# Moving PSUM evictions and two weight sums from VectorE to ScalarE in a state-space and ternary feed-forward kernel

## The chip, the cores and the metric

The kernel runs on one core of a Trainium2 chip. The metric is the device time of one execution in microseconds (us); three executions of the kernel before were timed, and one more was profiled. TensorE is called PE, VectorE DVE, ScalarE ACT, GpSimd POOL, and SyncE SP, as the profile does.

## The reference, cut to what matters

For B = 4 sequences of L = 256 tokens with E = 256 channels:

```
z  = layernorm(x)
xc = causal 4-tap depthwise convolution of (in_proj_w @ ctx) + conv_b ; u = silu(xc)
dt_lo, Bm, Cm = x_proj_w @ u ; delta = softplus(dt_proj_w @ dt_lo + dt_proj_b)
state[t] = state[t-1] * exp(delta[t] * A) + delta[t] * u[t] * Bm[t]      # 16 states for each channel
y  = (sum over the 16 states of state[t] * Cm[t] + D * u) * silu(z)
x2 = x + tanh(g_xattn) * y
h  = layernorm(x2)
gate, up = bitlinear(h, w_gate), bitlinear(h, w_up)                       # 256 -> 1024
out = x2 + tanh(g_ffn) * bitlinear(hadamard(silu(gate) * up), w_down)     # 1024 -> 256
bitlinear(v, w): v to 8-bit integers by its token's largest magnitude, in [-128, 127];
                 w to -1, 0, 1 by mean(|w|); product scaled back
```

## The kernel before, in words

A *round* k = 0 to 3 runs the 16 states of sequence k in 8 *steps* s, two states in each; step number g = 8k + s. Everything else is hung on these steps. In round k the kernel also works on the front of sequence k + 2 (convolution, projections, softplus, called `front`), on the token side of f = k - 1 (`new`: residual, second norm, quantization, gate and up), and on the last part of p = k - 2 (`old`: Hadamard, second quantization, down projection, result). A *tail* behind round 3 finishes sequences 2 and 3. Each engine has one list of instructions, written out by hand and executed in that order; semaphores tie the lists together. There is no planner. A wait therefore holds all that stands behind it in the same list.

One step of the recurrence:

- PE spreads rows of B over the partitions (`B_rows(m)`, L365, bank BC), four steps ahead. ACT copies them to SBUF (`copy_B(m)`, L732) and makes the decay factors by four exponentials (`decays(m)`, L742).
- POOL makes the drive, two halves of 128x512 each (`drives(m)`, L985), from that copy. It takes part in nothing that lies in PSUM.
- DVE scans (`scan(g)`, L1115, reads decay and drive in SBUF), and multiplies by the spread rows of C (`times_C(g)`, L1157, which PE makes with `C_rows(g)`, L378). PE transposes and adds up the products (`accumulate(g)`, L394).

In the order of DVE's list, step s of round k does the scan of g + 1 and then `times_C` of g.

The part around the change:

- Weights. Three sums of absolute values, 128x2048 each, on DVE: `weight_abs(0)` while the loads arrive, `weight_abs(1)` just ahead of round 0, `weight_abs(2)` in its step 0. When all three are there PE's `weight_sum` (round 0, step 2, ahead of `B_rows(6)` and `C_rows(3)`) adds over partitions, and DVE's `weight_means` (step 3) gives `winv`, on which POOL's three `weight_scale` wait. DVE rounds (`weight_round`), PE transposes (`weight_T`), DVE evicts (`weight_out`); these stay.
- In round 0 POOL's list is: drives 2, 3, 4, then `norm_z(0)` (L997), drives 5, `weight_scale(0)`, drives 6, `norm_z(1)`, `weight_scale(1)`, drives 7. ACT's `silu_z(0)` waits for `norm_z(0)`; PE's `gate_T(0)` waits for `silu_z(0)` and stands ahead of `C_rows(2)`; ACT's `high_pieces(1)` stands behind `silu_z(0)`, and DVE's `split(1)` in step 3 needs it.
- Tokens. PE transposes the quantized tokens (`tokens_T(f)`, step 3), the eviction `tokens_out(f)` writes qT (128x512 bf16), and PE's `gate(f, 0)` (step 4), `gate(f, 1)` and in round 1 `in_proj(3)` wait for it.
- Second quantization. DVE `absmax2`, ACT `quant_down`, DVE `round_down`, PE `q2_T(p, t)`, the eviction `q2_out(p, t)` to q2T (128x1024 bf16), PE `down(p, t)`, DVE `result(p, t)`. PE's `down(p, 0)` stands at the end of step 2, ahead of `tokens_T(f)`, `B_rows(g + 4)` and `C_rows(g + 1)` of step 3. PE's `down(p, 1)` stands at the start of step 6, ahead of `B_rows`, `up(f, 1)` and `C_rows(g + 1)`.

Both evictions also clamp from below at -128 (`ALU.max`).

Of the kernel before, what the change touches and what calls it, by code (L numbers as in the profile page):

```python
# [54 lines left out]
def gated_ssm_ffn(nc, x, ctx_1024, g_xattn, g_ffn, in_proj_w, conv_w, conv_b, x_proj_w, dt_proj_w, dt_proj_b,  # L55
                  A_log, D, w_gate, w_up, w_down, ident, hadamard, out):
    stack = ExitStack()
    with stack:
# [3 lines left out]
        def sem(name):  # L62
# [139 lines left out]
        dve_r2, act_xn, dve_ainv, act_xr = (sem(n) for n in ("dve_r2", "act_xn", "dve_ainv", "act_xr"))  # L202
        dve_stat2, act_r2, dve_q, pe_qT, dve_qT, pe_gate, pe_up, act_sg, dve_mul = (
            sem(n) for n in ("dve_stat2", "act_r2", "dve_q", "pe_qT", "dve_qT", "pe_gate", "pe_up", "act_sg", "dve_mul"))
        pool_fold, pe_tp, act_tp, pe_h, dve_sc, act_tq, dve_q2, pe_q2T, dve_q2T, pe_dn, dve_out = (
            sem(n) for n in ("pool_fold", "pe_tp", "act_tp", "pe_h", "dve_sc", "act_tq", "dve_q2", "pe_q2T", "dve_q2T",
                             "pe_dn", "dve_out"))
# [101 lines left out]
        def _(pe):  # L309
# [99 lines left out]
            def in_proj(n, halves=range(HALF)):  # L409

                if n == 1:
                    pe.wait_ge(act_setup, 4)
                    pe.wait_ge(dve_split, n)
                    pe.wait_ge(act_high0, n)
                    pe.wait_ge(act_dtlo, n)
                elif n == 2:
                    pass
                else:
                    pe.wait_ge(dve_qT, n - 2)
                for h in halves:  # L420
                    for d in range(DC):
                        last = nc.tensor.matmul(front_bank(n)[:, L * h + d:L * (h + 1)],
                                                inwT[:, DC - 1 - d, P * h:P * (h + 1)], ctxT[:, n, 0:L - d],
                                                start=(d == 0), stop=(d == DC - 1))
                if h == HALF - 1:
                    last.then_inc(pe_xin, 1)
# [53 lines left out]
            def gate(f, t):  # L480

                pe.wait_ge(dve_qT, f + 1)
# [12 lines left out]
                tokens_by(f, t, wgT, pe_gate)  # L495
# [55 lines left out]
            def q2_T(f, t):  # L551
                pe.wait_ge(dve_q2, LC * f + t + 1)
                if f < B - 2 and t == 0:
                    pe.wait_ge(act_tp, LC * f + 2)
                elif f < B - 2:
                    pe.wait_ge(dve_qT, f + 2)
                    if f + 4 < B:
                        pe.wait_ge(act_conv, f + 3)
                elif (f, t) == (B - 2, 0):
                    pe.wait_ge(dve_x2, B)  # L560
                elif (f, t) != (B - 1, 1):
                    pe.wait_ge(dve_out, LC * f + t)
                else:
                    pe.wait_ge(dve_qT, B)
                for a in range(NI):
# [4 lines left out]
            def down(f, t):  # L570
                pe.wait_ge(dve_q2T, LC * f + t + 1)
                for a in range(NI):
# [145 lines left out]
        def _(act):  # L718
# [172 lines left out]
            for m in range(1, AHEAD):  # L891
                copy_B(m)
                decays(m)
            for k in range(B):
                p, f, n = k - 2, k - 1, k + 2
                old, new, front = p >= 0, f >= 0, n < B
                for s in range(STEPS):
# [9 lines left out]
                    if s == 2:  # L907
# [3 lines left out]
                        if new:  # L911
                            scale_tokens(f)
                    if s == 3:
                        if old:
                            quant_down(p, 1)
                    if s == 7:
                        if front:
# [16 lines left out]
                    if s == 3:  # L934
                        if k == 0:
                            softplus(1)
                        if front:
                            conv_out(n)
# [154 lines left out]
        def _(dve):  # L1093
# [133 lines left out]

            def tokens_out(f):
                dve.wait_ge(pe_qT, f + 1)
                nc.vector.tensor_scalar(qT[:], X.bitcast(BF16)[:, 0:HALF * L].rearrange("p (h l) -> p h l", h=HALF),  # L1230
                                        -QB, None, ALU.max).then_inc(dve_qT, 1)

            def gate_times_up(f, t):
# [21 lines left out]
            def q2_out(f, t):  # L1255
                dve.wait_ge(pe_q2T, LC * f + t + 1)
                nc.vector.tensor_scalar(q2T[:, t], q2_bank(f, t).bitcast(BF16).rearrange("p (a c) -> p a c", a=NI),  # L1257
                                        -QB, None, ALU.max).then_inc(dve_q2T, 1)

# [56 lines left out]
            for k in range(DC):  # L1316
                for h in range(HALF):
                    last = nc.vector.tensor_scalar(inwk[:, k, h], inw[:, h], cw[:, h, k:k + 1], None, ALU.mult)
                if k % 2 == 1:
# [14 lines left out]
                                           op0=ALU.mult, op1=ALU.mult).then_inc(dve_r1, 1)  # L1334
            weight_abs(1)
            for k in range(B):
                p, f, n = k - 2, k - 1, k + 2
                old, new, front = p >= 0, f >= 0, n < B
                for s in range(STEPS):
# [7 lines left out]
                    if s == 4:  # L1347
                        if old:
                            round_down(p, 1)
                    if s == 6:  # L1350
                        if old:
                            q2_out(p, 1)
                    if g + 1 < B * STEPS:
# [12 lines left out]
                    if s == 3:  # L1366
# [4 lines left out]
                        if old:  # L1371
                            q2_out(p, 0)
                            absmax2(p, 1)
# [21 lines left out]
                    if s == 0:  # L1395
                        if new:
                            residual(f)
                        if k == 0:
                            weight_abs(2)
                    if s == 1:  # L1400
                        if old:
                            absmax2(p, 0)
                    if s == 3:
                        if new:
                            tokens_out(f)
                    if s == 4:
# [20 lines left out]
            round_down(p, 0)  # L1427
            tokens_out(f)
            absmax2(p, 1)
            q2_out(p, 0)  # L1430
            gate_times_up(f, 0)
# [4 lines left out]
            fold_last(1, dve, nc.vector, slice(0, DVE_COLS), dve_fold)  # L1436
            q2_out(p, 1)
            absmax2(f, 0)
            result(p, 1)
            round_down(f, 0)  # L1440
            absmax2(f, 1)
            q2_out(f, 0)
            round_down(f, 1)
            q2_out(f, 1)
            result(f, 0)
# [36 lines left out]
```

## Time and profile before

| | us |
|---|---|
| median of three runs | 283.89 |
| the three runs | 280.01, 283.89, 284.46 |
| the profiled execution | 282.87 |
| its span, first to last instruction | 280.7 |
| busy: DVE | 235.6 (84%) |
| busy: POOL | 194.4 (69%) |
| busy: PE | 186.5 (66%) |
| busy: ACT | 163.5 (58%) |

The span is the profiled execution's time less 2.2 us that lie around it. Busy time counts no waits. The mean granted clock of PE was 0.805 of full speed. "x2" behind an instruction in a timeline row means that two of a kind were merged; what stands in brackets is the idle time in front of it and what ended it, and "issue" there is a wait that the profile puts down to nothing.

### The profile page before, as it was taken

The numbers are of one execution on the slowest core, as the hardware profiler recorded it, in microseconds if no ns is written. First come the engines' busy times: TensorE is split into PE (matmuls) and PEld (weight loads), VectorE is DVE, ScalarE is ACT, GpSimd is POOL, SyncE is SP. The second block draws the span as 40 slices with busy tenths as digits, with TensorE's granted clock in tenths as the row PEclk, the third lists the DMA queues.
The fourth block names the chain that finished last, engine by engine and source line by source line (L and its number), as shares of the span: only waits on it lengthen the run. The fifth ranks groups of instructions, "written<-read, shape, count | busy, mean of one in ns | idle before, by whom it ended". The sixth has DMA issues, their size and how long they took to land. (4 is left out here: it accounts for less than half of the span.)

```text
span 280.7 us, 3113 instructions
## 1 busy us (share of the span) xinstructions
PE 186.5 (66%) x982; PEld 145.5 (52%) x988; DVE 235.6 (84%) x320; ACT 163.5 (58%) x286; POOL 194.4 (69%) x137
## 2 busy tenths in 40 slices
PE   4477665770865668686794939468678495695683
PEld 2344345560654457455593827357566275572662
DVE  4389999989989999478979996986999996558974
ACT  1487959922943993897089586834474541624131
POOL 1100794697997389999999999999996609305700
PEclk9999959596578556975579797955978889979599
DMA  2990000000000000000000000000000000000001
GB/s 57 290 358 15 2 0 2 0 0 0 0 2 1 0 0 0 4 0 0 1 0 0 2 0 21 0 19 1 0 0 2 20 0 21 0 0 0 19 21 37
DMA packets 8145, 6.29 MB, mean 22 GB/s; under 512 B 2202, under 2 KB 7874, under 8 KB 8130
## 3 DMA queue, kind: packets, MB, share of 16 engines
q1 hardware_dynamic: 7154, 6.02, 6.6%
q10 hardware_dynamic: 976, 0.09, 0.3%
q8 instruction: 8, 0.13, 0.2%
q14 instruction: 7, 0.06, 0.1%
HBM read 5.05 MB, written 1.05 MB: 22 GB/s over the span
## 5 line engine op out<-in xcount | busy, mean ns | idle before, releaser
L985 POOL TENSOR_TENSOR drive<-du,Bs 128x512 f32<-128x512 f32 x60 | 105.5, 1783 | 35.5 <-ACT Bs L732 34.1
L1115 DVE TENSOR_TENSOR_SCAN state<-decay,drive 128x1024 f32<-128x1024 f32 x32 | 87.8, 2744 | 15.7 <-issue 13.3
L742 ACT ACTIVATE decay<-delta,zero_c,aneg 128x255 f32<-128x255 f32 x128 | 66.4, 593 | 9.9 <-DVE delta L1139 9.9
L394 PE MATMUL PY<-id,prod 128*128 128x128 f32 x256 | 48.1, 351 | 1.4 <-DVE prod L1157 1.4
L394 PEld LDWEIGHTS PY<-id,prod 128*128 128x128 f32 x256 | 43.1, 188 | 2.8 <-DVE prod L1157 1.6
L1157 DVE TENSOR_TENSOR prod<-state,BC 128x1024 f32<-128x1024 f32 x32 | 38.5, 1202 | 0.1
L378 PE MATMUL BC<-bc,sel 96*128 96x256 bf16 x64 | 16.1, 345 | 27.2 <-DVE prod L1157 27.2
L837 ACT COPY hT<-GP 128x1024 f32<-128x1024 f32 x8 | 8.1, 1007 | 36.5 <-PE GP L521 36.5
L378 PEld LDWEIGHTS BC<-bc,sel 96*128 96x128 bf16 x64 | 6.0, 110 | 36.1 <-issue 34.2
L732 ACT COPY Bs<-BC 128x512 f32<-128x512 f32 x32 | 18.4, 576 | 9.4 <-PE BC L365 9.3
L1011 POOL TENSOR_TENSOR wnat<-wnat 128x512 f32<-128x512 f32 x12 | 23.2, 1931 | 0.0
L543 PE MATMUL UP<-wnat,hT 128*128 128x256 f32 x80 | 21.5, 429 | 1.1 <-ACT hT L837 1.1
L1010 POOL TENSOR_TENSOR wnat<-wnat 128x512 f32<-128x512 f32 x12 | 15.4, 1282 | 8.4 <-DVE wnat L1237 8.3
L365 PE MATMUL BC<-bc,sel 96*128 96x256 bf16 x64 | 15.5, 333 | 7.2 <-ACT Bs L732 6.9
L543 PEld LDWEIGHTS UP<-wnat,hT 128*128 128x128 f32 x80 | 17.3, 222 | 4.0 <-ACT hT L837 1.3
L505 PE MATMUL GP<-wT,qT 128*128 128x512 bf16 x28 | 8.7, 434 | 9.9 <-DVE ot L1265 7.2
L274 POOL TENSOR_TENSOR wnat<-wnat 128x160 f32<-128x160 f32 x6 | 4.1, 684 | 16.1 <-DVE wnat L1237 15.8
L521 PE MATMUL GP<-id,wnat 128*128 128x128 f32 x64 | 11.6, 343 | 4.4 <-POOL wnat L275 3.2
L843 ACT ACTIVATE ctxs<-UP,magic_c,sc 128x1024 f32<-128x1024 f32 x6 | 7.2, 1199 | 10.4 <-DVE sc L1247 10.4
L597 PE MATMUL UP<-id,wq 128*128 128x128 bf16 x48 | 5.0, 265 | 12.1 <-DVE wq L1282 8.9
L365 PEld LDWEIGHTS BC<-bc,sel 96*128 96x128 bf16 x64 | 6.3, 114 | 12.9 <-issue 10.4
L521 PEld LDWEIGHTS GP<-id,wnat 128*128 128x128 f32 x64 | 9.9, 181 | 5.7 <-DVE wnat L275 3.5
(185 smaller groups left out, 388.9 us busy)
## 6 DMA issues: line engine op xcount, KB each, us to landing
wnat<-in_L_ffn_w_gate_dram SPq DMA_DIRECT2D x1, 1024.0 KB, 9.9
xs<-in_x_dram SPq DMA_DIRECT2D x1, 1024.0 KB, 12.3
wnat<-in_L_ffn_w_up_dram SPq DMA_DIRECT2D x1, 1024.0 KB, 12.4
wnat<-in_L_ffn_w_down_dram SPq DMA_DIRECT2D x1, 1024.0 KB, 11.3
out_dram<-ot SPq DMA_DIRECT2D x8, 128.0 KB, 1.7
ctxs<-in_ctx_dram SPq DMA_DIRECT2D x1, 384.0 KB, 7.4
ctxs<-in_ctx_dram SPq DMA_DIRECT2D x1, 128.0 KB, 2.7
inw<-n_L_xattn_in_proj_w_dram SPq DMA_DIRECT2D x1, 128.0 KB, 2.7
```

Source lines behind the costliest of these rows:

```text
L365: last = nc.tensor.matmul(PB[:, L * n:L * (n + 1)], row_pick(NB * j + n), bc3[:, b, :], start=True, stop=True)
L378: last = nc.tensor.matmul(PC[:, L * n:L * (n + 1)], row_pick(DS + NB * j + n), bc3[:, b, :], start=True, stop=True)
L394: last = nc.tensor.matmul(PY[:, E * c + P * h:E * c + P * (h + 1)], prod[:, g % RING, h, n, P * c:P * (c + 1)], id32[:], is_transpose=True ...
L521: last = nc.tensor.transpose(GP[:, P * a:P * (a + 1)], src[:, t, P * a:P * (a + 1)], id32[:])
L543: last = nc.tensor.matmul(dst[:, E * (a // 2):E * (a // 2 + 1)], hT[:, t, a, :], had2[:, a % 2].rearrange("p i c -> p (i c)"), start=(a % ...
L732: nc.scalar.copy(Bs[:, m % RING], PB.rearrange("p (n l) -> p n l", n=NB)).then_inc(act_B, 1)
L742: last = nc.scalar.activation(decay[:, m % RING, h, n, 1:L], delta[:, b % 2, h, 1:L], ACT.Exp, bias=zero_c[:], scale=aneg[:, h, NB * j + n ...
L985: last = nc.gpsimd.tensor_tensor(drive[:, m % RING, h], du[:, b % 2, h, :].unsqueeze(1).to_broadcast([P, NB, L]), Bs[:, m % RING], ALU.mult)
L1010: nc.gpsimd.tensor_tensor(dst[:, :, 0, :], src[:, :, 0, :], src[:, :, 1, :], ALU.add)
L1011: nc.gpsimd.tensor_tensor(dst[:, :, 1, :], src[:, :, 0, :], src[:, :, 1, :], ALU.subtract).then_inc(done, 1)
L1115: nc.vector.tensor_tensor_scan(state[:, g % STATES].rearrange("p h n l -> p (h n l)"), decay[:, g % RING].rearrange("p h n l -> p (h n l)" ...
L1157: nc.vector.tensor_tensor(prod[:, g % RING].rearrange("p h n l -> p h (n l)"), state[:, g % STATES].rearrange("p h n l -> p h (n l)"), PC. ...
```

## The change

ACT takes over the evictions `tokens_out` (4 in all) and `q2_out` (8), as plain copies without the clamp, and the sums `weight_abs(1)` and `weight_abs(2)`, each as one activation with the function Abs that adds up its results and writes its elementwise output to wq. DVE keeps `weight_abs(0)`. The semaphores are renamed with them (`dve_qT` is `act_qT`, `dve_q2T` is `act_q2T`); PE's waits keep their places.

```
+            def tokens_out(f):
+                act.wait_ge(pe_qT, f + 1)
+                nc.scalar.copy(qT[:], X.bitcast(BF16)[:, 0:HALF * L].rearrange("p (h l) -> p h l", h=HALF)
+                               ).then_inc(act_qT, 1)
+            def q2_out(f, t):
+                act.wait_ge(pe_q2T, LC * f + t + 1)
+                nc.scalar.copy(q2T[:, t], q2_bank(f, t).bitcast(BF16).rearrange("p (a c) -> p a c", a=NI)
+                               ).then_inc(act_q2T, 1)
+            def weight_abs(m):
+                act.wait_ge(ld_w[m], 16)
+                nc.scalar.activation(wq[:, m], wnat[:, m], ACT.Abs, bias=zero_c[:], accum_out=wsum[:, m:m + 1]
+                                     ).then_inc(wabs_done, 1)
```

Where they stand in ACT's list:

```
             for m in range(1, AHEAD):
                 copy_B(m)
                 decays(m)
+            weight_abs(1)
...                                     # round k, step s, ahead of copy_B(g + 4) and decays(g + 4):
+                    if s == 1:
+                        if k == 0:
+                            weight_abs(2)
                     if s == 3:
                         if old:
                             quant_down(p, 1)
+                            q2_out(p, 0)
+                    if s == 6:
+                        if old:
+                            q2_out(p, 1)
...                                     # behind them, ahead of conv_out(n):
                     if s == 3:
+                        if new:
+                            tokens_out(f)
...                                     # tail
             quant_down(p, 0)
+            tokens_out(f)
             silu_gate(f, 0)
             quant_down(p, 1)
+            q2_out(p, 0)
             silu_gate(f, 1)
             inter_out(f, 0)
+            q2_out(p, 1)
             inter_out(f, 1)
             quant_down(f, 0)
+            q2_out(f, 0)
             quant_down(f, 1)
+            q2_out(f, 1)
```

In DVE's list `tokens_out(f)` stood behind `times_C` of step 3, `q2_out(p, 0)` in step 3 ahead of `absmax2(p, 1)`, `q2_out(p, 1)` at the start of step 6, `weight_abs(1)` ahead of `scan(1)`, and `weight_abs(2)` behind `times_C(0)`. They are removed there.

## Rows read from the trace of the kernel before

**Rows 1.** Two stretches: length, busy PE, weight loads, DVE, ACT, POOL, granted clock, DMA.
```profile
99.30:210.60 111.30, 79.00 (x410) 64.01 (x412) 95.03 (x116) 73.57 (x131) 110.24 (x66) 0.75 0.01 3
210.60:235.00 24.40, 17.19 (x108) 13.05 (x110) 24.05 (x23) 10.91 (x15) 13.30 (x9) 0.89 0.04 12
```

**Rows 2.** POOL's longest wait from 99.3 to 210.6 us: in total, times, longest.
```profile
POOL drive L985 <- ACT Bs L732: 0.9, 1, 0.9
```

**Rows 3.** DVE's groups by form: busy, mean ns of one, idle before.
```profile
L1270 DVE TENSOR_REDUCE wsum<-wnat 128x1 f32<-128x2048 f32 x3 | 6.8, 2279 | 2.1 <-DMA wnat<-in_L_ffn_w_gate_dram 2.1
L1257 DVE TENSOR_SCALAR q2T<-X 128x1024 bf16<-128x1024 bf16 x3 | 2.1, 687 | 0.7 <-PE X L566 0.7
L1230 DVE TENSOR_SCALAR qT<-X 128x512 bf16<-128x512 bf16 x4 | 1.7, 416 | 0.0
```

**Rows 4.** ACT's groups by form.
```profile
L837 ACT COPY hT<-GP 128x1024 f32<-128x1024 f32 x8 | 8.1, 1007 | 36.5 <-PE GP L521 36.5
L732 ACT COPY Bs<-BC 128x512 f32<-128x512 f32 x32 | 18.4, 576 | 9.4 <-PE BC L365 9.3
L797 ACT ACTIVATE spe<-spa,zero_c 128x512 f32<-128x512 f32 x4 | 2.9, 722 | 0.1
```

**Rows 5.** Timeline of DVE and POOL in round 1: start us, us, instruction.
```profile
114.51 2.30 DVE L1115 TENSOR_TENSOR_SCAN state<-decay,drive 128x1024 f32<-128x1024 f32 x1 [2.50 <-issue]
114.42 2.60 POOL L997 TENSOR_SCALAR zn<-xs,r,mr 128x256 f32<-128x256 f32 x1
117.01 0.55 POOL L997 TENSOR_SCALAR zn<-xs,r,mr 128x256 f32<-128x256 f32 x1
121.33 3.29 DVE L1115 TENSOR_TENSOR_SCAN state<-decay,drive 128x1024 f32<-128x1024 f32 x1 [3.40 <-issue]
122.42 3.26 POOL L985 TENSOR_TENSOR drive<-du,Bs 128x512 f32<-128x512 f32 x1
```

**Rows 6.** Timeline of round 0, all engines.
```profile
33.18 2.86 DVE L1115 TENSOR_TENSOR_SCAN state<-decay,drive 128x1024 f32<-128x1024 f32 x1
33.85 3.26 POOL L985 TENSOR_TENSOR drive<-du,Bs 128x512 f32<-128x512 f32 x1
37.07 2.27 DVE L1270 TENSOR_REDUCE wsum<-wnat 128x1 f32<-128x2048 f32 x1
37.06 1.28 POOL L985 TENSOR_TENSOR drive<-du,Bs 128x512 f32<-128x512 f32 x1
39.54 3.07 POOL L997 TENSOR_SCALAR zn<-xs,r,mr 128x256 f32<-128x256 f32 x2
42.65 0.72 ACT L771 ACTIVATE sz<-zn,zero_c 128x512 f32<-128x512 f32 x1 [3.54 <-POOL zn L997]
44.95 1.19 DVE L1157 TENSOR_TENSOR prod<-state,BC 128x1024 f32<-128x1024 f32 x1
45.46 0.59 ACT L732 COPY Bs<-BC 128x512 f32<-128x512 f32 x1
51.53 1.97 POOL L1016 TENSOR_SCALAR wnat<-wnat,winv 128x2048 f32<-128x2048 f32 x1 [2.72 <-DVE winv L1278]
59.10 2.29 DVE L1115 TENSOR_TENSOR_SCAN state<-decay,drive 128x1024 f32<-128x1024 f32 x1 [1.21 <-issue]
```

**Rows 7.** Timeline of round 3 from its step 3.
```profile
216.61 1.20 ACT L843 ACTIVATE ctxs<-UP,magic_c,sc 128x1024 f32<-128x1024 f32 x1 [3.73 <-DVE sc L1247]
222.84 1.49 PE L505 MATMUL GP<-wT,qT 128*128 128x512 bf16 x3 [3.62 <-DVE ot L1265]
228.91 1.28 ACT L850 ACT_TABLE_LOAD   x1
232.16 0.38 PE L378 MATMUL BC<-bc,sel 96*128 96x256 bf16 x2 [0.81 <-DVE prod L1157]
```

**Rows 8.** Timeline of the tail's end.
```profile
276.23 0.69 DVE L1257 TENSOR_SCALAR q2T<-X 128x1024 bf16<-128x1024 bf16 x1 [0.71 <-PE X L566]
276.98 1.05 PE L573 MATMUL X<-wT,q2T 128*128 128x256 bf16 x8
```

More of the change, by code:

```diff
@@ L202, in gated_ssm_ffn @@
         dve_r2, act_xn, dve_ainv, act_xr = (sem(n) for n in ("dve_r2", "act_xn", "dve_ainv", "act_xr"))
[L203 to L206, printed above, removed]
+        dve_stat2, act_r2, dve_q, pe_qT, act_qT, pe_gate, pe_up, act_sg, dve_mul = (
+            sem(n) for n in ("dve_stat2", "act_r2", "dve_q", "pe_qT", "act_qT", "pe_gate", "pe_up", "act_sg", "dve_mul"))
+        pool_fold, pe_tp, act_tp, pe_h, dve_sc, act_tq, dve_q2, pe_q2T, act_q2T, pe_dn, dve_out = (
+            sem(n) for n in ("pool_fold", "pe_tp", "act_tp", "pe_h", "dve_sc", "act_tq", "dve_q2", "pe_q2T", "act_q2T",
                              "pe_dn", "dve_out"))
@@ L418, in in_proj @@
                 else:
-                    pe.wait_ge(dve_qT, n - 2)
+                    pe.wait_ge(act_qT, n - 2)
                 for h in halves:
@@ L480, in gate @@
             def gate(f, t):
-                pe.wait_ge(dve_qT, f + 1)
+                pe.wait_ge(act_qT, f + 1)
                 if f == 0 and t == 0:
@@ L555, in q2_T @@
                 elif f < B - 2:
-                    pe.wait_ge(dve_qT, f + 2)
+                    pe.wait_ge(act_qT, f + 2)
                     if f + 4 < B:
@@ L563, in q2_T @@
                 else:
-                    pe.wait_ge(dve_qT, B)
+                    pe.wait_ge(act_qT, B)
                 for a in range(NI):
@@ L570, in down @@
             def down(f, t):
-                pe.wait_ge(dve_q2T, LC * f + t + 1)
+                pe.wait_ge(act_q2T, LC * f + t + 1)
                 for a in range(NI):
@@ L893, in _ @@
                 decays(m)
+            weight_abs(1)
             for k in range(B):
@@ L912, in _ @@
                             scale_tokens(f)
+                    if s == 1:
+                        if k == 0:
+                            weight_abs(2)
                     if s == 3:
@@ L915, in _ @@
                             quant_down(p, 1)
+                            q2_out(p, 0)
+                    if s == 6:
+                        if old:
+                            q2_out(p, 1)
                     if s == 7:
@@ L936, in _ @@
                             softplus(1)
+                        if new:
+                            tokens_out(f)
                         if front:
@@ L965, in _ @@
             quant_down(p, 0)
+            tokens_out(f)
             silu_gate(f, 0)
             quant_down(p, 1)
+            q2_out(p, 0)
             silu_gate(f, 1)
             inter_out(f, 0)
+            q2_out(p, 1)
             inter_out(f, 1)
             quant_down(f, 0)
+            q2_out(f, 0)
             quant_down(f, 1)
+            q2_out(f, 1)
         @block.gpsimd
@@ L1226, in round_tokens @@
                 nc.vector.tensor_scalar(q[:], xn[:], MAGIC + QB - 1, MAGIC, ALU.min, ALU.subtract).then_inc(dve_q, 1)
[L1228 to L1231, printed above, removed]
             def gate_times_up(f, t):
@@ L1253, in round_down @@
                 nc.vector.tensor_scalar(q2[:, t], tq, MAGIC + QB - 1, MAGIC, ALU.min, ALU.subtract).then_inc(dve_q2, 1)
[L1255 to L1258, printed above, removed]
             def result(f, t):
@@ L1334, in _ @@
                                            op0=ALU.mult, op1=ALU.mult).then_inc(dve_r1, 1)
-            weight_abs(1)
             for k in range(B):
@@ L1349, in _ @@
                             round_down(p, 1)
-                    if s == 6:
-                        if old:
-                            q2_out(p, 1)
                     if g + 1 < B * STEPS:
@@ L1371, in _ @@
                         if old:
-                            q2_out(p, 0)
                             absmax2(p, 1)
@@ L1397, in _ @@
                             residual(f)
-                        if k == 0:
-                            weight_abs(2)
                     if s == 1:
@@ L1402, in _ @@
                             absmax2(p, 0)
-                    if s == 3:
-                        if new:
-                            tokens_out(f)
                     if s == 4:
@@ L1427, in _ @@
             round_down(p, 0)
-            tokens_out(f)
             absmax2(p, 1)
-            q2_out(p, 0)
             gate_times_up(f, 0)
@@ L1436, in _ @@
             fold_last(1, dve, nc.vector, slice(0, DVE_COLS), dve_fold)
-            q2_out(p, 1)
             absmax2(f, 0)
@@ L1441, in _ @@
             absmax2(f, 1)
-            q2_out(f, 0)
             round_down(f, 1)
-            q2_out(f, 1)
             result(f, 0)
```

## The prediction

> **What bounds the kernel now.** I read three views: the busy time by stretches, the waits, and the timelines of DVE, POOL, ACT and PE one beside the other. DVE is busy 84% of the span, which suggests that work taken from it comes back as time. The stretches say something else. From 99.3 to 210.6 us, step 1 of round 1 to step 1 of round 3, POOL is busy for 110.24 of 111.30 us and DVE for only 95.03 [rows 1]. POOL's longest wait in that stretch is one of 0.9 us for ACT's copy of B [rows 2], and DVE's scans wait there for drives (2.50 and 3.40 us of "issue" ahead of two of them [rows 5]). So POOL sets the time of that stretch. DVE sets it in round 0, where the reader finds it packed nearly without a gap, and in round 3 from 210.6 us on (24.05 of 24.40 us busy [rows 1]). In the tail it is a chain through all engines.
>
> One rule of this kernel decides the rest, and the timelines show it: a scan and a POOL instruction never run side by side. A drive half alone takes 1.28 us [rows 6], and 3.26 when a scan is in front of it [rows 5, 6]. The scan alone takes 2.30 [rows 5]; when it was released by the end of a drive and POOL had its next half at hand, that half went first and the scan took 3.29 [rows 5]. With `norm_z` next it was the other way: the scan went first (2.30) and the first of the two instructions took 2.60 in place of 0.55 [rows 5]. From the scan at 33.18 us, held until POOL's half ended at 33.85, its own hold is 33.18 + 2.86 - 33.85 = 2.19 us. But the sum of absolute weights on DVE does not hold POOL: during the 2.27 us of it at 37.07 POOL ran a half in 1.28 [rows 6]. DVE's sums are time in which POOL runs free.
> By the Trainium skill (GPSIMD Engine Reference, section Specifications) GpSimd's way to SBUF is shared with VectorE and contended by DVE instructions with two SBUF inputs or in a two-port mode. By that rule, the trace agrees; it names no price for it.
>
> **The change part by part.** *Weight sums, round 0.* Two instructions of 2.28 us leave DVE [rows 3]. On ACT each is one activation over 2048 columns. The trace has none so wide: 512 columns from SBUF with a bias take 0.722, and copies cost (1.007 - 0.576) / 512 = 0.84 ns for each further column [rows 4], so 0.722 + 1536 x 0.84 ns = 2.0 us. Nothing makes it cheaper than that slope; the handing out of the sum is not in any row, and I bound it by a second pass, 4.1 us in all. I take 2.0, nearest to the rows.
> By the Trainium skill (ScalarE: Activation LUTs, section What ACT_TABLE_LOAD costs) such an activation takes about 1.99 us at 2048 columns; it says nothing of the sum's output. The total would be the same.
>
> I replay the start. POOL's second half of drive 2 started at 33.85 - 1.25 - 1.25 = 31.35.
> - Now scan 1 is first at hand at 31.0 us, where `weight_abs(1)` began. It gets through at 31.35 and ends at 31.35 + 2.19 = 33.5. The second half of drive 2 ends at 31.35 + 3.26 = 34.6 and not 32.6.
> - Scan 2 is released at 34.7, behind the first half of drive 3, and ends at 38.0. The second half of drive 3 ends at 35.8 + 3.26 = 39.1.
> - Scan 3: released at 39.15, ends at 42.45. The second half of drive 4 ends at 40.3 + 3.26 = 43.5. ACT's copy of B 4, 2.0 us later behind `weight_abs(1)`, is done by 37.1 and thus hidden (it is needed at 39.0); if the sum took 4.1 us it would be needed just then.
> - `norm_z(0)` now starts at 43.5 and not at 39.54 [rows 6], free of scans: 2 x 0.55, so it ends at 44.6, where it ended at 39.54 + 3.07 = 42.6. DVE has won 4.5 us and POOL has lost 2.0.
>
> All that DVE has next hangs on POOL's loss. `silu_z(0)`, which waited 3.54 us for `norm_z(0)` already [rows 6], runs at 44.65 and not 42.65; PE's C rows of step 2 stand behind it, so `times_C(2)` runs at 46.35 and not at 44.95 [rows 6] (DVE had it late by 0.6 for its own packing). `split(1)` follows, 1.4 late.
> ACT then reaches `weight_abs(2)` at 47.4 and `copy_B(5)` at 49.4, where it was at 45.46 [rows 6]: 2.0 by POOL, 2.0 by the sum. Drive 5, which waits for it and for scan 4 (49.0 to 51.2), ends at 53.55, so scan 5 starts 1.1 late. `winv` comes at 51.7, only 0.3 late, but `weight_scale(0)` (1.97 us at 51.53 [rows 6]) now stands behind drive 5 and beside scan 5, and ends at 57.6 and not 53.5. `weight_round(0)` gets in behind a drive half at 58.8, the second half of drive 6 ends at 61.2, and scan 6 starts at 61.3 and not at 59.10 [rows 6]: +2.2 us; had the scale gone before scan 5, +2.0. Softplus of sequence 1, 4.0 us later on ACT, ends at 61.0, ahead of its use at 64. Behind scan 6 DVE is packed and POOL waits for it, up to the start of the POOL-bound stretch, so the loss stays. **I take +2.1.** Bounds: -0.6 if POOL lost nothing (C rows of step 2 would end at 44.3 and let DVE start 0.65 sooner), +4.2 with the sum at 4.1 us.
>
> *Rounds 1 and 2: nothing.* `tokens_out` costs 0.58 on ACT and `q2_out` 1.01 (rows for the same width from PSUM in [rows 4]) against 0.69 for the latter on DVE [rows 3]. ACT reaches them behind four exponentials or `quant_down`, and PE stands at `down` or `in_proj(3)` meanwhile. By the replay, `in_proj(3)` comes 0.9 later, and copies of B at most 2.6 (behind `down(0, 1)`). All of it is under POOL's queue: its copies of B lay ready 7 us ahead at these places, 2.6 at the least. The cover is POOL's being late; where it is gone, as in round 3, the same delays cost their length.
>
> *Round 3, steps 3 to 7.* DVE loses 0.7 (`q2_out(1, 0)`), 0.4 (tokens, half the columns) and 0.7 (`q2_out(1, 1)`), 1.8 us in all. What comes in its place: `quant_down(1, 1)` at 216.0 (216.61 before [rows 7]), `q2_out(1, 0)` to 218.1, PE's `down(1, 0)` and `tokens_T(2)` behind it, the last copy of B to 220.3 and its decays, `tokens_out(2)` to 222.8. That meets PE's `gate(2, 0)`, which ran at 222.84 behind a result [rows 7]: no change. But `q2_out(1, 1)` now stands behind both `silu_gate` and the table load at 228.91 [rows 7], so it starts at 229.95 and ends at 230.95. PE's `down(1, 1)`, `up(2, 1)` and the C rows of the last step follow, in that order, 0.85 + 0.85 + 0.4 us: 233.1, where the C rows ended at 232.55 [rows 7], and DVE has `gate_times_up(2, 1)` between. **+0.45**, with the 1.8 us of DVE lost. Bounds: -1.8 and +2.
>
> *Tail.* `q2_out(2, 1)` leaves DVE and gives `absmax2(3, 0)` 1.1 us, but ACT's `inter_out(3, 1)` waits behind it and the Hadamard products of the last tile start as before: 0. The last eviction was hidden: it ended at 276.92, and PE's last `down` began at 276.98 [rows 8]. With 1.01 in place of 0.69 it ends 0.3 later: **+0.2**; bounds 0 and +1.
> The Trainium skill speaks against the evictions (ScalarE: Activation LUTs, section Rules for kernel authors): simple arithmetic belongs on VectorE, up to about three times faster in bf16. The rows show 1.01 to 0.69, a factor of 1.5 from PSUM. By a factor of three each of the eight would take 2.1 us.
>
> Sum: 2.1 + 0.45 + 0.2 = +2.7 on the profiled execution's 282.87 us (span 280.7 and 2.2 around it): **285.5 us**. That execution lies 1.0 below the median, inside the three runs, and I leave the forecast on it.
>
> **The rivals.**
> 1. *DVE's time comes back in part*: in round 0 the order of scans and halves turns out so that POOL loses nothing (-0.6), and in round 3 PE is ready in time (-1.8). Against it: the fixed pattern of 3.26 and 3.29 us. Time 282.87 - 2.4 = 280.5.
> 2. *DVE is the bound throughout*, as its 84% would have it: 2 x 2.28 + 8 x 0.69 + 4 x 0.42 = 11.8 less, 271.1. Against it stands POOL's stretch.
> 3. *The order of PE's list makes it slower by far.* PE waits at `down` for an ACT eviction, with B rows, C rows and `up` behind it. In round 2 I have `gate_times_up(1, 1)` reached with 1 to 2 us in hand; from the point where ACT is over 2 us later than in my replay (a longer sum, a PE at the lower clock), POOL waits for DVE or for a copy of B. Price: 2 us at each of steps 3 and 6 of round 2 on top of the forecast, or at steps 3 and 6 of round 3: +4, 289.5.
> 4. *ScalarE's evictions cost three times DVE's*: 1.1 us more at `q2_out(1, 0)`, at `q2_out(1, 1)` and at two of the tail, 285.5 + 4.4 = 289.9. Against it: every ACT copy in [rows 4]. (The page just named would give this.)
>
> **How the numbers follow.** Forecast 0.58; rival 1: 0.18; rival 2: 0.04; rival 3: 0.17; rival 4: 0.03. The likeliest case alone spans 283.5 to 288, by the two orders at `weight_scale(0)` and the bounds of round 3. The range of 279.8 to 290.5 holds rivals 1 and 3 and 9 in 10 of the sum with 4.1 us; outside are rival 2 and the far ends. Faster by over 2% (below 277.2, about what a measurement of this kernel can tell from no change) 0.06; slower by over 2% (above 288.5): most of rivals 3 and 4, 0.16; within: 0.78.
>
> **What the profile after would show.** Scans 1 to 3 close together, scans 2 and 3 at 3.3 us; `norm_z(0)` ending at about 44.6; two ACT rows of 2.0 us; scan 6 at 61.3; POOL again busy without a gap from about 101 to 213; `q2_out(1, 1)` behind the table load in round 3 and PE's last C rows waiting for it, where they waited for DVE. I am wrong if `norm_z(0)` does not move, if POOL has gaps in round 2, or if ACT's sum is far from 2.0.

## The result and the profile after

Four runs of the changed kernel have a median of 286.48 us (285.84 to 287.11), four of the kernel before 283.69. The ratio is 1.0141 (95% interval 1.0095 to 1.0187), which is 4.0 us, where the medians differ by 2.8. Medians here and below are of all runs of a kernel, ratios and their intervals of its fast runs alone (those within 1.5% of its fastest), and since runs of the kernel before lie between 280.01 and 284.46 us, the two can differ by over 1 us. Three later sets of 23 to 29 runs of it have medians of 282.04, 282.78 and 282.42, and by them 286.48 is 3.7 to 4.4 us slower. The change costs 1.4%. The forecast was 285.5, +2.7.

The page of the profiled execution (287.11 us, span 285.0) has DVE busy for 227.3 us, 8.3 less than before, and ACT for 177.1, 13.6 more; POOL has 195.4 and PE 186.8, each within 1 us of before. Its chain of waits gives DVE 13%, POOL 8%, PE 8%, issue 5% and ACT 5%: no engine is *the* bound. DVE did lose its work, and the time did not come back.

Two stretches cut nearly as in [rows 1] (the same code stands 3.1 us later here): length, busy PE, weight loads, DVE, ACT, POOL, granted clock, DMA.

```profile
99.30:212.00 112.70, 77.28 (x416) 61.95 (x418) 94.48 (x110) 78.28 (x139) 110.76 (x67) 0.79 0.01 3
212.00:236.00 24.00, 18.13 (x111) 14.17 (x112) 21.99 (x27) 14.65 (x20) 14.51 (x9) 0.86 0.03 10
```

POOL is again nearly without a gap in the first (1.9 us idle in all; its longest wait is one of 0.91 us at 101.6, as long as that of [rows 2]). In the second DVE, which had 24.05 of 24.40 us, now has 2.0 us of idle time: the work taken away has turned into waiting.

ACT's groups by form, which answer to [rows 3, 4].

```profile
L858 ACT ACTIVATE wq<-wnat,zero_c 128x2048 bf16<-128x2048 f32 x2 | 4.0, 1998 | 0.0
L853 ACT COPY q2T<-X 128x1024 bf16<-128x1024 bf16 x3 | 3.0, 1006 | 1.9 <-PE X L566 1.9
L848 ACT COPY qT<-X 128x512 bf16<-128x512 bf16 x4 | 2.3, 568 | 0.0
L858 ACT ACTIVATION_READ_ACCUMULATOR wq<-wnat,zero_c 128x1 f32 x2 | 0.4, 189 | 0.0
```

The sum is the 2.0 us of the forecast, and handing it out is a small instruction of 0.19 us: nearly the lower bound, not a second pass. The evictions cost 1.01 and 0.57.

Round 0 (the timeline of all engines, as [rows 6]; scan 0 began at 26.35 here and at 26.78 before, so a time of the forecast is to be read 0.43 earlier).

```profile
29.30 13.74 POOL L1015 TENSOR_TENSOR drive<-du,Bs 128x512 f32<-128x512 f32 x6 [19.56 <-ACT Bs L732]
30.55 2.54 DVE L1145 TENSOR_TENSOR_SCAN state<-decay,drive 128x1024 f32<-128x1024 f32 x1
34.27 3.27 DVE L1145 TENSOR_TENSOR_SCAN state<-decay,drive 128x1024 f32<-128x1024 f32 x1
38.70 3.28 DVE L1145 TENSOR_TENSOR_SCAN state<-decay,drive 128x1024 f32<-128x1024 f32 x1
43.03 1.08 POOL L1027 TENSOR_SCALAR zn<-xs,r,mr 128x256 f32<-128x256 f32 x2
44.15 0.72 ACT L771 ACTIVATE sz<-zn,zero_c 128x512 f32<-128x512 f32 x1 [3.42 <-POOL zn L1027]
46.57 1.22 DVE L1187 TENSOR_TENSOR prod<-state,BC 128x1024 f32<-128x1024 f32 x1 [4.59 <-PE BC L378]
46.96 2.00 ACT L858 ACTIVATE wq<-wnat,zero_c 128x2048 bf16<-128x2048 f32 x1
49.08 0.58 ACT L732 COPY Bs<-BC 128x512 f32<-128x512 f32 x1
49.74 3.87 POOL L1015 TENSOR_TENSOR drive<-du,Bs 128x512 f32<-128x512 f32 x2 [5.63 <-ACT Bs L732]
53.59 1.97 POOL L1046 TENSOR_SCALAR wnat<-wnat,winv 128x2048 f32<-128x2048 f32 x1
53.70 4.00 DVE L1145 TENSOR_TENSOR_SCAN state<-decay,drive 128x1024 f32<-128x1024 f32 x1
61.16 2.29 DVE L1145 TENSOR_TENSOR_SCAN state<-decay,drive 128x1024 f32<-128x1024 f32 x1 [1.22 <-issue]
```

The reader is to see one chain. The scans stand close together, two at 3.3 us; POOL's six drive halves take 13.74 us, and the norm behind them ends at 44.1, 1.9 after its old place counted from scan 0. ACT waits 3.42 us for it, PE's C rows wait for ACT, and the 4.5 us that DVE won stand at 46.57 as 4.59 us of waiting for those rows. Then ACT has its second sum ahead of the copy of B, and POOL waits 5.63 us for that copy. From scan 0 to scan 6 it is 34.81 us and was 32.32.

Round 3 (timeline of ACT, PE and DVE, as [rows 7]; everything is 3.2 us later here by what came before).

```profile
220.28 1.00 ACT L853 COPY q2T<-GP 128x1024 bf16<-128x1024 bf16 x1
221.34 1.05 PE L573 MATMUL GP<-wT,q2T 128*128 128x256 bf16 x8 [2.94 <-ACT q2T L853]
226.50 0.81 PE L505 MATMUL GP<-wT,qT 128*128 128x512 bf16 x3 [1.21 <-ACT qT L848]
230.98 1.28 ACT L865 ACT_TABLE_LOAD   x1
232.27 1.01 ACT L853 COPY q2T<-X 128x1024 bf16<-128x1024 bf16 x1
233.34 1.05 PE L573 MATMUL X<-wT,q2T 128*128 128x256 bf16 x8 [1.66 <-ACT q2T L853]
234.43 0.48 DVE L1285 SCALAR_TENSOR_TENSOR ot<-X,dq,x 128x256 f32<-128x256 f32 x1 [1.07 <-PE X L573]
235.09 0.38 PE L378 MATMUL BC<-bc,sel 96*128 96x256 bf16 x2
```

PE now waits for ACT at three places, the last behind ACT's table load, and DVE waits for PE. The end of the tail (as [rows 8]):

```profile
277.81 1.03 PE L566 MATMUL X<-id,wq 128*128 128x128 bf16 x8 [3.22 <-DVE wq L1278]
278.64 1.92 PE L573 MATMUL PY<-wT,q2T 128*128 128x256 bf16 x8
278.88 1.01 ACT L853 COPY q2T<-X 128x1024 bf16<-128x1024 bf16 x1 [1.85 <-PE X L566]
280.35 1.91 PE L573 MATMUL X<-wT,q2T 128*128 128x256 bf16 x8
```

The last two groups took 1.92 and 1.91 us, where they took 1.04 and 1.05. The granted clock of this stretch (columns as above, the clock behind POOL's busy time):

```profile
278.60:282.20 3.60, 3.60 (x19) 2.32 (x16) 0.48 (x1) 1.01 (x1) 0.00 (x0) 0.50 0.07 23
```

0.50 of full speed, the lower level (1.2 GHz), behind 3.2 us in which PE waited; the same stretch of before has 1.00. The wait alone doesn't decide it: A below has the same one and then the full clock (0.62 us for the same eight transposes).

**The span in pieces.** Scan g is the start of the scan of step g, "last C" that of the last `times_C`, the tail ends at the start of DVE's last `result`; each column is a difference of two row starts in the profiled execution (us).

| kernel | 0 to 6 | 6 to 10 | 10 to 28 | 28 to last C | tail |
|---|---|---|---|---|---|
| before | 32.32 | 34.07 | 117.66 | 22.68 | 44.56 |
| after | 34.81 | 35.15 | 117.68 | 22.55 | 45.76 |
| A evictions only | 32.26 | 35.18 | 117.68 | 24.59 | 44.05 |
| B sums only | 34.82 | 35.19 | 117.18 | 23.30 | 45.69 |
| C sums on both | 32.85 | 35.18 | 117.66 | 23.37 | 44.81 |
| D sums, norm first | 32.66 | 34.06 | 117.57 | 22.90 | 44.63 |
| E before, norm first | 31.25 | 35.16 | 117.62 | 22.68 | 44.67 |
| F after, round 2 later | 34.81 | 35.19 | 117.65 | 24.56 | 44.02 |
| G after, round 3 later | 34.82 | 35.19 | 117.20 | 25.51 | 43.99 |
| H round 3 on ACT | 32.32 | 34.07 | 117.68 | 22.53 | 44.60 |
| I tail on ACT | 32.28 | 35.15 | 117.66 | 22.69 | 45.77 |
| J POOL relieved | 32.44 | 34.06 | 116.04 | 23.30 | 45.64 |
| K norm first, relieved | 31.09 | 35.18 | 115.26 | 22.67 | 44.67 |
| L as K, tail on ACT | 31.09 | 34.07 | 115.71 | 23.29 | 44.09 |

For the changed kernel: +2.49 +1.08 +0.02 -0.13 +1.20, with scan 0 earlier by 0.43: +4.23, and the profiled executions differ by 4.24. The first column depends on the kernel, to within 0.2 us for the same round 0.

The second takes one of two values, 34.1 or 35.2. That is not the change: H and I have the same code up to scan 10 and differ by 1.08 us. PE's transposes, then a scan, in the kernel before and in the changed one:

```profile
82.69 0.63 PE L597 MATMUL UP<-id,wq 128*128 128x128 bf16 x8
85.69 2.56 DVE L1115 TENSOR_TENSOR_SCAN state<-decay,drive 128x1024 f32<-128x1024 f32 x1
84.75 1.06 PE L597 MATMUL UP<-id,wq 128*128 128x128 bf16 x8
88.19 3.36 DVE L1145 TENSOR_TENSOR_SCAN state<-decay,drive 128x1024 f32<-128x1024 f32 x1
```

The eight transposes take 0.6 to 0.9 us in every profile of 34.1, and 1.06, PE's lower clock, in every one of 35.2. DVE's `weight_out` waits for them and its scan, behind it, is 0.3 to 0.5 us later. It thereby comes behind one more of POOL's drive halves and takes 3.4 us in place of 2.4 to 2.6. So a little lost on PE becomes 1.1 us through the order of a scan and a drive half. The last two columns are mixed by the clock as well, and there times must decide.

### The profile page after: what moved, and what is told of

Read it like the earlier page. It is cut to its first block and busy times, and to the rows that moved or that the text cites. A ratio compares the mean times of both kernels' runs of the same rounds, so it can differ in the third digit from the quotient of the medians.

```text
span 285.0 us, 3115 instructions
## 1 busy us (share of the span) xinstructions
PE 186.8 (66%) x982; PEld 144.1 (51%) x988; DVE 227.3 (80%) x306; ACT 177.1 (62%) x302; POOL 195.4 (69%) x137
## 3 DMA queue, kind: packets, MB, share of 16 engines
HBM read 5.05 MB, written 1.05 MB: 21 GB/s over the span
## 5 line engine op out<-in xcount | busy, mean ns | idle before, releaser
L1015 POOL TENSOR_TENSOR drive<-du,Bs 128x512 f32<-128x512 f32 x60 | 108.4, 1832 | 42.6 <-ACT Bs L732 41.2
L1145 DVE TENSOR_TENSOR_SCAN state<-decay,drive 128x1024 f32<-128x1024 f32 x32 | 88.2, 2756 | 17.8 <-issue 16.1
L394 PE MATMUL PY<-id,prod 128*128 128x128 f32 x256 | 47.4, 347 | 1.5 <-DVE prod L1187 1.5
L394 PEld LDWEIGHTS PY<-id,prod 128*128 128x128 f32 x256 | 42.4, 186 | 2.9 <-DVE prod L1187 1.7
L378 PE MATMUL BC<-bc,sel 96*128 96x256 bf16 x64 | 16.2, 346 | 15.4 <-DVE prod L1187 15.4
L365 PE MATMUL BC<-bc,sel 96*128 96x256 bf16 x64 | 15.8, 338 | 5.7 <-ACT Bs L732 5.7
L1040 POOL TENSOR_TENSOR wnat<-wnat 128x512 f32<-128x512 f32 x12 | 15.4, 1285 | 4.5 <-DVE wnat L1262 4.3
L378 PEld LDWEIGHTS BC<-bc,sel 96*128 96x128 bf16 x64 | 6.7, 117 | 23.0 <-issue 20.2
L274 POOL TENSOR_TENSOR wnat<-wnat 128x160 f32<-128x160 f32 x6 | 4.1, 685 | 17.8 <-DVE wnat L1262 17.5
L521 PE MATMUL GP<-id,wnat 128*128 128x128 f32 x64 | 10.5, 318 | 5.3 <-POOL wnat L1041 3.0
L521 PEld LDWEIGHTS GP<-id,wnat 128*128 128x128 f32 x64 | 8.9, 165 | 6.9 <-POOL wnat L1041 3.1
L505 PE MATMUL GP<-wT,qT 128*128 128x512 bf16 x28 | 8.1, 412 | 6.3 <-ACT wq L833 3.9
L365 PEld LDWEIGHTS BC<-bc,sel 96*128 96x128 bf16 x64 | 6.4, 115 | 11.3 <-issue 9.1
```

The costliest lines, as they stand in the source:

```text
L365: last = nc.tensor.matmul(PB[:, L * n:L * (n + 1)], row_pick(NB * j + n), bc3[:, b, :], start=True, stop=True)
L378: last = nc.tensor.matmul(PC[:, L * n:L * (n + 1)], row_pick(DS + NB * j + n), bc3[:, b, :], start=True, stop=True)
L394: last = nc.tensor.matmul(PY[:, E * c + P * h:E * c + P * (h + 1)], prod[:, g % RING, h, n, P * c:P * (c + 1)], id32[:], is_transpose=True ...
L521: last = nc.tensor.transpose(GP[:, P * a:P * (a + 1)], src[:, t, P * a:P * (a + 1)], id32[:])
L1015: last = nc.gpsimd.tensor_tensor(drive[:, m % RING, h], du[:, b % 2, h, :].unsqueeze(1).to_broadcast([P, NB, L]), Bs[:, m % RING], ALU.mult)
L1040: nc.gpsimd.tensor_tensor(dst[:, :, 0, :], src[:, :, 0, :], src[:, :, 1, :], ALU.add)
```

## The experiments

**A. Evictions alone** (both sums back on DVE, at their old places).

```
-            weight_abs(1)                 # ACT, ahead of the rounds
-                        if k == 0:
-                            weight_abs(2)     # ACT, step 1
+            weight_abs(1)                 # DVE, ahead of scan(1)
+                            weight_abs(2)     # DVE, behind times_C(0)
```

> The changed kernel with both sums of absolute weights back on VectorE at their old places; the eight down evictions and four token evictions stay on ScalarE. Theory (the loss is made at the start, because the sums on VectorE were time in which GpSimd ran free): scan 6 starts where it did before, within 0.3 us, and the loss of the start is gone; what is left is the late part alone, between -0.5 and +1.5 us against the kernel before. Rival (evictions on ScalarE hold TensorE and with it the C rows): +2 to +3 us stay.

283.64 us, ratio 1.0029 (0.9998 to 1.0059): +0.8 us. Scan 6 is back at 32.26 us behind scan 0. PE's rows of its round 3 and of its last `down`:

```profile
218.52 1.05 PE L573 MATMUL GP<-wT,q2T 128*128 128x256 bf16 x8 [2.75 <-ACT q2T L853]
223.12 1.56 PE L505 MATMUL GP<-wT,qT 128*128 128x512 bf16 x4 [2.02 <-ACT qT L848]
224.91 1.91 PE L394 MATMUL PY<-id,prod 128*128 128x128 f32 x8
278.02 1.05 PE L573 MATMUL X<-wT,q2T 128*128 128x256 bf16 x8 [0.23 <-ACT q2T L853]
```

The last `down`, at full clock here, waits 0.23 us for ACT's copy: the hidden eviction has come out, by about what the forecast put on it.

**B. Sums alone** (the kernel before with the two sums on ACT, at the change's places).

> The kernel before with only the two sums of absolute weights moved to ScalarE. Theory: +2.5 to +3.2 us, nearly all of the change's loss; norm_z(0) ends 1.9 us later against the scans than before, scan 6 starts about 2.4 us later than before when counted from scan 1. Rival (evictions): within 1 us of the kernel before, or faster by part of the 4.5 us that leave VectorE.

285.39 us, 1.0106 (1.0072 to 1.014): +3.0 us, interval +2.0 to +3.9. 1.0029 x 1.0106 = 1.0135, against 1.0141 for the whole: A and B add up, and the two sums are three quarters of it. Counted from scan 0, scan 6 is 2.50 us late (counted from scan 1, as the expectation has it, 4.7, since scan 1 itself comes 2.2 sooner).

**C. Sums on both.** B, and DVE makes the two sums as well, into a tile that nobody reads.

```
+                nc.vector.tensor_reduce(wspare[:, m:m + 1], wnat[:, m], AX.X, ALU.add, apply_absolute_value=True)
```

> As the run with only the sums moved, but VectorE also reads the same weights at the old places with an extra sum whose result nobody uses. That is 4.5 us more work on the busiest engine. Theory of the shared way to SBUF: GpSimd gets its free time back, norm_z(0) ends as early as before, and the kernel is 1 to 2 us FASTER than with the work left out (so +0.8 to +1.8 us against before, what stays being the 2 us of weight_abs(2) ahead of the copy of B 5). Rival (the loss is only ScalarE's own 2 x 2.2 us, in its queue): VectorE's extra work changes nothing or costs, +2.5 us or more.

283.86 us, 1.0055 (1.0014 to 1.0096): +1.6 us, so 1.4 us *less* than B with 4.5 us more work on DVE. The two intervals overlap; from scan 0 to scan 6 the profiles have 32.85 and 34.82, 1.97 less. POOL and DVE in its round 0:

```profile
29.26 9.79 POOL L995 TENSOR_TENSOR drive<-du,Bs 128x512 f32<-128x512 f32 x6 [19.33 <-ACT Bs L733]
36.54 2.27 DVE L1285 TENSOR_REDUCE wspare<-wnat 128x1 f32<-128x2048 f32 x1
39.03 3.06 POOL L1007 TENSOR_SCALAR zn<-xs,r,mr 128x256 f32<-128x256 f32 x2
```

The six drive halves take 9.79 us, where they took 13.74 (13.73 in B), and the norm ends 15.8 us behind scan 0, as in the kernel before. This settles the mechanism in the trace: DVE's sum was time in which POOL ran free. Whether an idle DVE that held its scans back as long would do the same was not run.

**D. Sums on ACT, norm first.** B with POOL's `norm_z(0)` one place earlier, ahead of drives 4.

```
-                    if s == 1:
+                    if s == 0:
                         if k == 0:
                             norm_z(0)
```

> As the run with only the sums moved, but GpSimd does norm_z(0) ahead of drive 4, not behind it. Theory: silu_z(0), the C rows of step 2 and all of ScalarE's list behind them move 2.3 us earlier, and the loss is nearly repaid: -0.5 to +0.8 us against before. Rival (norm_z(0) is not what the start hangs on; the later copy of B 5 alone is): +2 us or more stay.

283.18 us, 0.9991 (0.9935 to 1.0047): -1.8 to +1.3 us. By the medians of all runs (283.18, and 282.04 for the kernel before) it would be 1.1 us slower.

```profile
37.24 3.12 POOL L1006 TENSOR_SCALAR zn<-xs,r,mr 128x256 f32<-128x256 f32 x2
40.33 2.49 POOL L994 TENSOR_TENSOR drive<-du,Bs 128x512 f32<-128x512 f32 x2
43.03 1.22 DVE L1166 TENSOR_TENSOR prod<-state,BC 128x1024 f32<-128x1024 f32 x1 [3.40 <-PE BC L378]
```

The norm costs 3.12 us, since a scan stands in front of it, and still is ready 15.4 us behind scan 0, where it was 17.8 in B. The wait at `times_C(2)` falls from 4.59 to 3.40 us, and from scan 0 to scan 6 it is 32.66 us where B has 34.82 and the kernel before 32.32. The order of one list repays 2.2 of the 2.5 us there; by time the repayment is seen (B +2.0 to +3.9), its full size is not.

**E. The kernel before, norm first.** The same move without the change.

> The kernel before with one step moved: GpSimd does norm_z(0) ahead of drive 4. Nothing of the change is in it. Theory: norm_z(0) runs under VectorE's second sum, the copy of B 5 and drive 5 come about 3 us sooner, scan 4 is free of drive 5 (2.3 us and not 3.2), winv comes 0.9 us sooner: -0.5 to -1.3 us against before. Rival (round 0 hangs on VectorE's own work alone): 0.

281.37 us, 0.9951 (0.9911 to 0.9991): -1.4 us. Beside DVE's second sum the norm takes 1.08 us on POOL, where it took 3.07:

```profile
35.55 1.08 POOL L997 TENSOR_SCALAR zn<-xs,r,mr 128x256 f32<-128x256 f32 x2
```

Scan 0 to scan 6 is 31.25, so the norm's place cost the kernel before 1.07 us too.

**F. Round 2 later.** The changed kernel with an idle table load ahead of each `q2_out` of round 2: 1.28 us more on ACT at the two places of rival 3.

```
-            def q2_out(f, t):
+            def q2_out(f, t, late=False):
+                if late:
+                    for_exp()                      # the table load
-                            q2_out(p, 0)
+                            q2_out(p, 0, k == 2)   # and q2_out(p, 1) likewise
```

> The changed kernel with an extra, idle table load of 1.28 us on ScalarE ahead of each of the two q2_out evictions of round 2 (same table set, nothing else changed). Theory (GpSimd bounds round 2 and hides ScalarE's delays): 0 to +0.5 us against the changed kernel, scan 28 within 0.3 us of its place there. Rival 3 of the prediction (a late eviction holds TensorE's list and reaches the end): +1.3 us or more.

286.24 us, 1.0145 (1.0092 to 1.0198), as the changed kernel. DVE around scan 25:

```profile
187.95 0.48 DVE L1287 SCALAR_TENSOR_TENSOR ot<-X,dq,x 128x256 f32<-128x256 f32 x1 [2.20 <-PE X L573]
190.14 1.28 DVE L1264 SCALAR_TENSOR_TENSOR wnat<-UP,us,wq 128x1024 f32<-128x1024 f32 x1 [1.71 <-PE UP L505]
192.47 2.63 DVE L1147 TENSOR_TENSOR_SCAN state<-decay,drive 128x1024 f32<-128x1024 f32 x1
```

DVE waits 3.9 us in two pieces and scan 25 is 3.1 us late (it starts 167.06 us behind scan 0 and not 163.93 as in the changed kernel), yet scan 10 to scan 28 is 117.65 us, as before: POOL's queue swallows it whole. So the cover in round 2 is at least 3 us deep, beyond the point from which rival 3 was to decide.

**G. Round 3 later.** The same load in round 3.

> The same two extra table loads of 1.28 us, but ahead of the two q2_out evictions of round 3. Theory (GpSimd no longer bounds, the same delay costs its length where TensorE waits for it): +1.3 to +2.6 us against the changed kernel, and the last times_C later by that against scan 28. Rival (these evictions are hidden there as well): 0 to +0.5 us.

286.75 us, 1.0167 (1.0112 to 1.0222); between its ratio and F's are 0.6 us, and the intervals overlap. Against the changed kernel it is 0.7 us, under the +1.3 expected and not clear of the rival. Scan 28 to last C is 25.51, where F and A have 24.56 and 24.59: +0.95 for 2.56 us of delay. Against the 22.55 of the changed kernel it is +2.96, of which 1.3 come from PE's matmuls in front, at the lower clock (the next C rows stand 4.4 us behind scan 28 and not 3.2). So the profiles show no cover as in round 2, and leave the size open between 1.0 and 1.7 us; by time the experiment does not decide.

**H. Round 3 alone on ACT**, and **I. the tail alone on ACT**, each with the other evictions on DVE.

> The kernel before with only round 3's three evictions (tokens, two down) on ScalarE. Theory, from the traces of the two kernels with all evictions there: +1.0 to +1.9 us between scan 28 and the last times_C (24.2 to 24.9 us where it was 22.7 to 23.4), so +1 to +2 us in all. The prediction's term: +0.45. Rival (VectorE's packed list gains what leaves it): -0.5 to -1.8 us.

> The kernel before with only the tail's five evictions on ScalarE. Theory: -0.3 to -0.7 us, last times_C to last result 44.0 us at the full TensorE clock at the end. Rival (prediction's tail term): +0.2 us.

H: 283.77 us, 1.0057 (1.0017 to 1.0097), +1.6 us. Its profiled execution shows nothing of that: 22.53 to last C, with the same waits as the changed kernel. I: 283.75, 1.0044 (1.0004 to 1.0083), +1.2 us, where I had expected a small gain. PE in its tail:

```profile
256.22 1.75 PE L505 MATMUL UP<-wT,qT 128*128 128x512 bf16 x4 [2.07 <-ACT wq L833]
274.46 1.03 PE L566 MATMUL X<-id,wq 128*128 128x128 bf16 x8 [3.22 <-DVE wq L1268]
277.00 1.91 PE L573 MATMUL X<-wT,q2T 128*128 128x256 bf16 x8
```

Its last `down` has no wait and runs at the lower clock, half of full speed. H and I make 2.8 us together and A, which holds both, 0.8 (0 to 1.7); the intervals touch, and the split between round 3 and the tail isn't settled.

**J. POOL relieved.** The kernel before, with `norm_z` of sequences 2 and 3 and the product delta x u of theirs moved from POOL to DVE (step 5 of rounds 1 and 2): more work for the busiest engine.

```
+                    if s == 5:
+                        if 1 <= k < B - 1:
+                            norm_z(k + 1)
+                            du_of(k + 1, dve, nc.vector)
```

> The kernel before, with norm_z(2), norm_z(3), and the products du of sequences 2 and 3 moved from GpSimd to VectorE (step 5 of rounds 1 and 2, ahead of the scan). VectorE is the engine that is busy 84% of the span. Theory (GpSimd bounds 99 to 211 us): GpSimd loses 2.4 us of own work in each of the two rounds, of which some 0.7 to 1 us comes back as time in which VectorE holds the shared way: scan 28 comes 2.5 to 4 us sooner and the kernel is 2 to 4 us faster than before. Rival (VectorE bounds throughout): +1 to +2 us, its added work.

280.95 us, 0.9926 (0.9879 to 0.9972): -2.1 us. DVE is busy for 243.3 us and was for 235.6, POOL for 188.4 and was for 194.4.

```profile
110.41 12.03 POOL L983 TENSOR_TENSOR drive<-du,Bs 128x512 f32<-128x512 f32 x6
110.42 2.70 DVE L1161 TENSOR_SCALAR zn<-xs,r,mr 128x256 f32<-128x256 f32 x2
113.03 1.76 DVE L249 TENSOR_TENSOR du<-delta,u 128x512 f32<-128x512 f32 x1
114.72 3.35 DVE L1110 TENSOR_TENSOR_SCAN state<-decay,drive 128x1024 f32<-128x1024 f32 x1
```

DVE's waits of 2.50 and 3.40 us [rows 5] are gone. Scan 28 comes 1.5 us sooner counted from scan 0, under the 2.5 to 4 expected, though the time is in its range: the norm took 2.70 us on DVE with POOL's drives beside it, and POOL's six halves 12.03 in place of 6 x 1.28, two scans among them. And POOL has gaps now, one of 3.40 us in round 2, where DVE with its added work comes late:

```profile
176.94 1.27 POOL L1008 TENSOR_TENSOR wnat<-wnat 128x512 f32<-128x512 f32 x1 [3.40 <-DVE wnat L1240]
```

So the two hold each other up whoever does the work, and the relief is used up in part by a wait for the engine that took it over.

**K. Norm first and POOL relieved** (E and J together), and **L. the same with the tail's evictions on ACT**.

> Both steps that paid by themselves, on the kernel before: norm_z(0) ahead of drive 4, and norm_z(2), norm_z(3) and the products du of sequences 2 and 3 on VectorE. They act in different stretches (round 0; rounds 1 and 2), so they should add: ratio about 0.9951 x 0.9926 = 0.988, -3.0 to -4.0 us, counted from scan 0 scan 28 about 2.7 us sooner than before. Rival (what one gives is lost to the other): no better than the better of the two, -2.1 us.

> As the run before it, and the one token eviction and four down evictions of the tail on ScalarE; those of the rounds stay on VectorE. In the traces at the same TensorE clock the tail with the evictions on ScalarE was 0.5 to 0.7 us shorter (44.0 us from the last times_C to the last result, against 44.6). Theory: a further -0.3 to -0.7 us. Rival (the tail term of the prediction, +0.2): +0.2 us.

K: 278.74 us, 0.9867 (0.9813 to 0.9921), -3.7 us; 0.9951 x 0.9926 = 0.988, so the two add up. It is the fastest version, 7.7 us below the changed kernel. L: 278.99, 0.9886 (0.9835 to 0.9938): nothing gained, +0.5 us by the ratios and inside their noise. What L was expected to gain had been read from tails that differ in PE's clock (see the tail below).

## Why the prediction was right, and where it was off

- *What bounds.* Right. POOL sets rounds 1 and 2 (117.66 us from scan 10 to 28 before, 117.68 after), and DVE's 84% was no bound: C and J give DVE more to do and are faster. Rival 2 is refuted.
- *The start, +2.1.* The mechanism was right step by step; the size was +2.49 in the profile and +3.0 (2.0 to 3.9) by time in B. Scan 0 being 0.43 earlier, the norm was due at 44.2 and ended at 44.1, scans 2 and 3 took 3.27 and 3.28 (forecast 3.3), the copy of B 5 came at 49.08 (due at 49.0) and scan 6 at 61.16 (due at 60.9). What was off by 0.3 is the order at `weight_scale(0)`: it got in ahead of scan 5, which then took 4.00 us. The replay had priced that order 0.2 *lower* than the other; the measured one is longer than either. C parts the loss: 1.4 us of the time (1.97 in the profile) is POOL's lost free time, and +0.5 in the profile, up to 1.6 by time, is ACT's own 2.0 us ahead of the copy of B.
- *The lower bound -0.6 and rival 1.* Refuted for the start: POOL lost its free time in full. C and D bring it back, one by sums on DVE again, the other by a new order.
- *Rounds 1 and 2, zero.* Right (F), with a deeper cover than I had counted on.
- *Round 3, +0.45.* The waits came at the places named; by H the term was too small, by A it need not be. In the one profiled execution the stretch from scan 28 on is 22.55 us and was 22.68, nothing lost; by time H has +1.6 (0.5 to 2.7). The clock hides the difference. Before, `gate(2, 0)` and what follows it ran at the lower clock: 1.49 us for three matmuls of 128x512 [rows 7], and 3.3 us from their start to the transposes behind `accumulate`. After, and in H, it is 0.81 and 1.7. That gives back some 1.6 us, an estimate from these rows, as much as H has lost by time. A and F, with the lower clock there (1.56 us for four, 1.91 for eight of 128x128), take 24.6, and no profile with DVE's evictions over 23.4. What the waits cost at equal clock no run shows by itself.
- *The tail, +0.2.* Mechanism and size were right but for the clock: the 0.23 us of A are the wait as foreseen, and F and G have it too. Around it, PE's clock falls differently in the two kinds of tail. PE's group of eight at 27.2 us behind the last C takes 1.94 in the kernel before and 1.06 in A, F and G, 0.9 less; with 0.3 more at the last eviction their tail is 44.0 and not 44.6. In the changed kernel, I and L the last two groups take 1.9 each, 1.7 more together, hence 45.8. L's 44.09 only seems to speak against that:

```profile
244.43 3.72 PE L541 MATMUL BC<-wnat,hT 128*128 128x256 f32 x16
```

The same sixteen matmuls take 5.4 in A, I and the changed kernel, so L had won 1.7 us ahead of it. Both last groups were at the lower clock in three of the six profiles with ACT's evictions in the tail, and in none of the eight with DVE's (B and J had it in the first and part of the second). That is in line with the +1.2 (0.1 to 2.3) of I by time; whether the evictions bring the lower clock about stays open.
- *Rival 3.* Its place in round 2 is refuted (F); in round 3 some 1.0 to 1.7 of 2.6 us of delay come out in the profile (G), 0.7 by time and within noise, and not 4.
- *Rival 4.* Refuted: 1.01 us, a factor of 1.5 to DVE's 0.69, and 0.57 to 0.42 for the tokens. The Trainium skill (ScalarE: Activation LUTs, Rules for kernel authors) has VectorE up to about three times faster in bf16; that is an upper end, which these copies out of PSUM do not reach.

The sum was +2.7 where the times say about +4.0. Of the 1.3 us missing, 0.4 (profile) to 0.9 (time) belong to the start; A has +0.8 for round 3 and the tail together, where the forecast had 0.65, and the rest is inside the noise. That the profiled executions differ by 4.24, near the 4.0 of the ratio, is in part luck: +1.08 of it is the turn of a scan behind scan 6, and in the tail the clock gives 1.7 at the end and takes back 0.9 before it.

## What to carry to other kernels

An engine that is busy for 84% need not be the bound: cut the span into stretches, find in each who never waits, and ask what a removed instruction let its neighbours do. Here DVE's sums were time in which POOL ran at full speed, so that taking them away lengthened POOL's queue and gave DVE 4.6 us of waiting. Where one engine is held up by another, as POOL is here by the scans, the order of its list (E, -1.4 us for one move) and work taken off it (J, -2.1 us) paid in this kernel, and work taken off the busy engine did not.

## What the runs showed of the hardware that I had not expected

- A wide instruction of POOL in front of a scan holds it for its whole length. The scan beside the 1.97 us `weight_scale` took 4.00 us in the changed kernel (and 4.00 and 4.01 in C and D), where beside a drive half it takes 3.28 and alone 2.29. The Trainium skill (GPSIMD Engine Reference, Specifications) says that the two engines contend for SBUF; the trace agrees and gives the price, which is exclusion for a whole instruction, both ways.
- DVE's own smaller instructions are slow beside drives too: the norm took 2.70 us on DVE for two instructions of 256 columns (J), with one large input from SBUF. `round_tokens`, 512 columns in one instruction of the same kind, took 0.77 in round 1 of before. That the norm is held there for a drive half is my reading; no trace has it alone on DVE.
- Where TensorE's clock falls differs between executions of the same code, and a difference of 0.2 to 0.4 us on PE can grow: it decided whether a scan or a drive half went first and made 34.1 or 35.2 us from scan 6 to scan 10. In the last `down` it makes 1.04 or 1.91 us for eight matmuls. A single profiled execution can hide over 1 us of a change, as H shows, or add as much to it, as the +1.08 of the changed kernel.
